# Delta rule and feed-forward of a two-layer block in one program block, and layer norms whose shift is taken off later

### What does this kernel compute?

```python
x = x + layernorm(delta_attention(layernorm(x)))      # gated delta rule, 2 x 1024 rows of 256, 16 heads of 128
x = x + layernorm(ffn(layernorm(x)))                  # h = silu(x Wg) * (x Wu), y = h Wd; weights are integers less 128, scaled
x = x + layernorm(attention(layernorm(x)))            # causal, 16 heads of 16, then a dense layer
x = x + layernorm(experts(layernorm(x)))              # 16 experts, the best four, and a shared one

def layernorm(x, eps=1e-5):
    m, v = mean(x), var(x)                            # of each row
    return (x - m) / sqrt(v + eps)
```

### What was edited?

The two blocks become one: each engine runs its delta rule and goes on with the feed-forward, with semaphores only. In the last three slots of the delta rule now stand: the load of the feed-forward's last two weight pieces and of X, the six weight conversions on ACT (`ff.make`), the statistics, merge and norm of the first four tiles, their transposes on PE, and the first three `up` and the first `down` of the feed-forward. For that, buffers of the delta rule, the feed-forward, the attention and the experts are laid over each other in one room of 64 KB per partition. The last state update of the delta rule, which nothing reads, is gone. The norm behind a layer adds `y * rstd` to X in one operation on DVE (`dve_merge`) instead of a DVE pass and a POOL addition; the left out `mean * rstd` is one number per row, which the next norm's own mean takes away, and which POOL takes off X at the end. The transposes of the second round, the values' banks and the order of the heads' operations are changed as well, and the output goes out tile by tile.

```diff
-    def dve_apply_y(self, dve, n):
+    def dve_merge(self, dve, n, loaded=None, count=16):
         nc, m = self.nc, self.size
-        dve.wait_ge(self.y_rstd, n - self.y_done + 1)
+        dve.wait_ge(self.y_rstd, self.yb + n + 1)
+        if loaded is not None:
+            dve.wait_ge(loaded, count)
         for j in range(m):
-            t = m * n + j
-            if t - m * self.y_done >= m:
-                dve.wait_ge(self.x_added, t - m * self.y_done - m + 1)
-            nc.vector.tensor_scalar(self.yn[:, j, :], self.Y(self.blocks[n][j]), self.mv[:, t, 0:1], self.rstd[:, t:t + 1],
-                                    ALU.subtract, ALU.mult).then_inc(self.y_normed, 1)
+            t, c = m * n + j, self.blocks[n][j]
+            nc.vector.scalar_tensor_tensor(self.X[:, c, :], self.Y(c), self.rstd[:, t:t + 1], self.X[:, c, :], ALU.mult, ALU.add).then_inc(self.x_added, 1)
...
+    def pool_shift(self, pool, n, first, to, done):
+        nc, m = self.nc, self.size
+        at = m * n + first
+        pool.wait_ge(self.y_rstd, self.yb + n + 1)
+        nc.gpsimd.tensor_tensor(to, self.mv[:, at:at + NO, 0], self.rstd[:, at:at + NO], ALU.mult).then_inc(done, 1)
...
-    def pool_y_add(self, pool, n):
-        nc, m = self.nc, self.size
-        for j in range(m):
-            t, c = m * n + j, self.blocks[n][j]
-            pool.wait_ge(self.y_normed, t - m * self.y_done + 1)
-            nc.gpsimd.tensor_tensor(self.X[:, c, :], self.X[:, c, :], self.yn[:, j, :], ALU.add).then_inc(self.x_added, 1)
...
-                sp.wait_ge(su_ready.sem, su_ready.after(BACK[1]))
-                for n, cs in enumerate(NORM_BLOCKS):
-                    sp.dma_start(X[:, cs[0]:cs[-1] + 1, :], A_input.rearrange("(c p) d -> p c d", p=P)[:, cs[0]:cs[-1] + 1, :]).then_inc(x_again[n], 16)
-                sp.wait_ge(out_ready.sem, out_ready.after(BACK[1]))
+                sp.wait_ge(qk_silu.sem, qk_silu.after(FRONT[1]))
+                sp.wait_ge(v_silu.sem, v_silu.after(FRONT[1]))
                 ffn.load(sp, 4)
                 ffn.load(sp, 5)
+                for n, cs in enumerate(NORM_BLOCKS):
+                    sp.wait_ge(su_ready.sem, su_ready.after(BACK[1] - 2 + n))
+                    sp.dma_start(X[:, cs[0]:cs[-1] + 1, :], A_input.rearrange("(c p) d -> p c d", p=P)[:, cs[0]:cs[-1] + 1, :]).then_inc(x_again[n], 16)
...
                 unit_diagonal(d + 2)
+                ff.n1.pool_y(pool, 0)
                 out_factors(d + 2)
-                pool.wait_ge(y_var, 1)
-                nc.gpsimd.tensor_tensor(y_rstd[:], y_rstd[:], half[:, 0:1].broadcast_to([P, len(first_tiles)]), ALU.pow).then_inc(y_inverted, 1)
+                ff.n1.pool_x(pool, 0)
                 out_factors(d + 3)
                 out_factors(d + 4)
-                pool.wait_ge(x_again[0], 16)
-                for t in first_tiles:
-                    pool.wait_ge(y_normed, t + 1)
-                    nc.gpsimd.tensor_tensor(X[:, t, :], X[:, t, :], Acc[:, t, :], ALU.add)
...
+                act.wait_ge(projected, PIECES * SLOTS)
                 for s in (d + 2, d + 3):
                     scale_qs(s)
                     copy_y(s)
...
                     copy_zt(s - 1)
                     copy_level(s, 4)
                     gate_to_silu(s)
+                    ff.make(act, 3 * (s - d - 2))
                     copy_level(s, 5)
+                    ff.make(act, 3 * (s - d - 2) + 1)
                     square_z(s)
+                    ff.make(act, 3 * (s - d - 2) + 2)
                     copy_level(s, 6)
+                ff.n1.act_lay(act, 0)
                 scale_qs(d + 4)
                 copy_y(d + 4)
                 scale_z(d + 3)
                 copy_zt(d + 3)
                 gate_to_silu(d + 4)
                 square_z(d + 4)
+                act.wait_ge(ffn.scales_loaded, 48)
+                ff.silu(act, 0)
                 scale_z(d + 4)
+                ff.silu(act, 1)
+                ff.cast_h(act, 0)
                 copy_zt(d + 4)
...
-                for s in (d + 2, d + 3):
-                    right_sides(s)
-                    weigh_y(s)
-                    update_state(s)
-                    sum_o(s)
-                    mask_level(s, 4)
-                    gate_o(s)
-                    mask_level(s, 5)
-                    add_out(s - 1)
-                    mask_level(s, 6)
-                    if s == d + 2:
-                        first_tiles_stats()
-                    else:
-                        first_tiles_norm()
+                s = d + 2
+                right_sides(s)
+                dve.wait_ge(out_added.sem, out_added.after(d))
+                ff.n1.dve_stats_y(dve, 0)
+                weigh_y(s)
+                update_state(s)
+                sum_o(s)
+                mask_level(s, 4)
+                gate_o(s)
+                mask_level(s, 5)
+                add_out(s - 1)
+                mask_level(s, 6)
+                ff.n1.dve_merge(dve, 0, x_again[0], 32)
+                ff.n1.dve_stats_x(dve, 0)
+                s = d + 3
+                right_sides(s)
+                weigh_y(s)
+                update_state(s)
+                sum_o(s)
+                mask_level(s, 4)
+                gate_o(s)
+                mask_level(s, 5)
+                dve.wait_ge(v_silu.sem, v_silu.after(FRONT[1]))
+                ff.n1.dve_norm_x(dve, 0)
+                add_out(s - 1)
+                mask_level(s, 6)
+                ff.n1.dve_rest(dve, 0)
                 right_sides(d + 4)
-                weigh_y(d + 4)
-                update_state(d + 4)
                 sum_o(d + 4)
+                gate_o(d + 4)
                 add_out(d + 3)
-                gate_o(d + 4)
+                ff.gated(dve, 0)
+                ff.gated(dve, 1)
                 add_out(d + 4)
...
+                pe.wait_ge(convolved, PIECES * SLOTS)
+                ff.n1.pe_turn(pe, 0, None, 0)
                 meet_state(d + 4)
                 solve_y(d + 4)
                 project_gate(d + 4)
-                state_of_y(d + 4)
                 outputs_of_y(d + 4)
                 turn_z(d + 3)
+                pe.wait_ge(*ff.n1.is_laid(4))
+                pe.wait_ge(ffn.made, 6)
+                ff.up(pe, 0)
                 output(d + 3)
+                pe.wait_ge(tx_copied.sem, tx_copied.after(d + 3))
+                ff.up(pe, 1)
+                ff.up(pe, 2)
                 turn_z(d + 4)
+                pe.wait_ge(gate_silu.sem, gate_silu.after(d + 4))
+                ff.down(pe, 0)
                 output(d + 4)
...
+    def make(self, act, i):
+        ffn = self.ffn
+        act.wait_ge(ffn.piece_loaded[i], 16)
+        self.nc.scalar.activation(ffn.Wr[:, i, :], ffn.raw(i), ACT.Copy, bias=-ZERO_POINT).then_inc(ffn.made, 1)
...
-                n1.pe_turn(pe, 0, None, 0)
-                pe.wait_ge(n1.laid, 4)
-                pe.wait_ge(ffn.made, 6)
-                for i in range(IT):
-                    up(0, i, i % 2)
-                    if i >= 2:
-                        down(0, i - 2)
-                n1.pe_turn(pe, 1, n1.laid, 2)
-                down(0, IT - 2)
-                down(0, IT - 1)
-                pe.wait_ge(n1.laid, 8)
-                for i in range(IT):
-                    up(1, i, i % 2)
-                    if i >= 2:
-                        down(1, i - 2)
-                    if i == 5:
-                        n2.pe_turn(pe, 0, n1.laid, 6)
-                down(1, IT - 2)
-                down(1, IT - 1)
+                for g in range(3, IT):
+                    ff.up(pe, g)
+                    ff.down(pe, g - 2)
+                n1.pe_turn(pe, 1, None, 0)
+                ff.down(pe, IT - 2)
+                ff.down(pe, IT - 1)
+                pe.wait_ge(*n1.is_laid(8))
+                for g in range(IT, 2 * IT):
+                    ff.up(pe, g)
+                    if g >= IT + 2:
+                        ff.down(pe, g - 2)
+                    if g == IT + 5:
+                        n2.pe_turn(pe, 0, n1.laid, n1.xt + 6)
+                ff.down(pe, 2 * IT - 2)
+                ff.down(pe, 2 * IT - 1)
                 pe.wait_ge(att.loaded, att.LOADED)
-                pe.wait_ge(n2.laid, 4)
-                for x in range(2):
-                    pe.wait_ge(h_ready, 2 * IT - 1 + x)
-                    queries_keys(x)
+                pe.wait_ge(*n2.is_laid(4))
+                pe.wait_ge(ff.h_ready, 2 * IT - 1)
+                queries_keys(0)
                 for j in range(4):
                     values(0, j)
-                n2.pe_turn(pe, 1, v_added, 2)
-                pe.wait_ge(n2.laid, 8)
+                pe.wait_ge(ff.h_ready, 2 * IT)
+                queries_keys(1)
+                n2.pe_turn(pe, 1, None, 0)
+                pe.wait_ge(*n2.is_laid(8))
                 for x in range(2, len(ITEMS)):
                     pe.wait_ge(rotated, x - 1)
                     queries_keys(x)
                 for j in range(4):
```

(159 more changed lines are left out.)

456 lines of the change are left out of this document (215 added, 241 removed).

### What did one profiled run look like?

How to read it: one execution, slowest core, us unless ns; L and a number is a source line. 1 busy time by engine, 2 the same in 40 slices (tenths; PEclk the granted TensorE clock), 3 DMA queues, 4 the chain that set the end, 5 groups by cost and what they waited for, 6 DMA issues and landing times. The chain is left out here.

```text
span 1077.7 us, 27941 instructions; the slowest of 8 cores (1067.8 to 1077.7 us)
## 1 busy us (share of the span) xinstructions
PE 936.2 (87%) x10044; PEld 767.5 (71%) x10044; DVE 687.3 (64%) x1802; ACT 670.6 (62%) x2005; POOL 516.6 (48%) x1423
## 2 busy tenths in 40 slices
PE   3788999999998999999899999989857887698697
PEld 2576887888887888888788888877745664344585
DVE  4766776777767677776677767754424545686444
ACT  2565778877888777878878787875434322475110
POOL 2545557755665756665776565656223441000100
PEclk8676999999999999999999999998877897699799
DMA  6202221122322121152211124212123003370600
GB/s 169 60 12 46 56 55 36 35 48 55 81 68 65 38 54 36 35 123 48 64 35 35 45 58 118 54 44 57 25 78 100 1 1 58 60 176 2 175 1 11
DMA packets 142689, 62.47 MB, mean 58 GB/s; under 512 B 62167, under 2 KB 137495, under 8 KB 142552
## 3 DMA queue, kind: packets, MB, share of 16 engines
q1 hardware_dynamic: 140104, 59.09, 22.9%
q10 hardware_dynamic: 2448, 1.60, 0.6%
HBM read 45.29 MB, written 11.27 MB: 52 GB/s over the span
## 5 line engine op out<-in xcount | busy, mean ns | idle before, releaser
L1058 DVE SCALAR_TENSOR_TENSOR dr_conv<-PS,dr_cw,dr_conv 128x256 f32<-128x256 f32 x576 | 276.7, 481 | 79.3 <-ACT dr_conv L799 68.6
L1327 PE MATMUL PS<-dr_Xh,dr_Wph 128*128 128x260 f32 x384 | 129.7, 338 | 10.4 <-DVE dr_conv L1058 10.4
L799 ACT ACTIVATE dr_conv<-PS,dr_cw 128x256 f32<-128x256 f32 x192 | 91.8, 478 | 71.2 <-PE PS L1327 66.8
L623 POOL TENSOR_TENSOR dr_Db<-dr_Db,dr_Dm 32x14 f32<-32x14 f32 (+6 forms) x448 | 114.3, 255 | 35.1
L619 POOL TENSOR_TENSOR dr_Dm<-dr_Db 32x14 f32<-32x14 f32 (+6 forms) x448 | 112.2, 251 | 30.1
L1327 PE MATMUL PS<-dr_Xl,dr_Wph 128*128 128x260 f32 x384 | 112.1, 292 | 0.0
L1327 PE MATMUL PS<-dr_Xh,dr_Wpl 128*128 128x260 f32 x384 | 111.5, 290 | 0.0
L607 POOL TENSOR_TENSOR dr_Qsq<-dr_QK 128x512 f32<-128x512 f32 x32 | 33.3, 1040 | 156.8 <-ACT dr_QK L810 149.9
L206 POOL TENSOR_TENSOR n_rstd<-n_rstd,half 128x4 f32<-128x4 f32 (+1 forms) x5 | 4.4, 884 | 180.0 <-DVE n_rstd L159 180.0
L1327 PEld LDWEIGHTS PS<-dr_Xh,dr_Wph 128*128 128x128 f32 x384 | 76.3, 199 | 16.1 <-issue 11.4
L1327 PEld LDWEIGHTS PS<-dr_Xl,dr_Wph 128*128 128x128 f32 x384 | 76.6, 200 | 0.2
(11 more groups left out here) (289 smaller groups left out, 2536.7 us busy)
## 6 DMA issues: line engine op xcount, KB each, us to landing
dr_am<-dr_AM SPq DMA_DIRECT2D x32, 256.0 KB, 2.2
dr_Tm<-dr_t SPq DMA_DIRECT2D x32, 256.0 KB, 3.0
dr_Xm<-dr_x SPq DMA_DIRECT2D x32, 256.0 KB, 3.6
ff_W<-in_L_W_qkv SPq DMA_DIRECT2D x18, 256.0 KB, 5.6
he_ks<-he_KX SPq DMA_DIRECT2D x32, 96.0 KB, 2.7
ex_W_rest<-in_w SPq DMA_DIRECT2D x12, 256.0 KB, 6.3
ff_W<-in_L_W_ab SPq DMA_DIRECT2D x8, 256.0 KB, 4.8
ff_W<-in_L_W_o SPq DMA_DIRECT2D x4, 512.0 KB, 7.9
```

The costliest lines, as they stand in the source:

```text
L623: nc.gpsimd.tensor_tensor(D[:, 0:k, k + 1:], D[:, 0:k, k + 1:], prod, ALU.add).then_inc(base_steps.sem, 1)
L799: nc.scalar.activation(conv[:, pair % 2, kind, u, :], bank[g % 2][:, 1:1 + 2 * P], ACT.Copy, scale=cw[:, pair // (NC // 2) % 2, kind, u, 0 ...
L1058: nc.vector.scalar_tensor_tensor(out, src[:, 1 + j:1 + j + 2 * P], cw[:, pair // (NC // 2) % 2, kind, u, j:j + 1], out, ALU.mult, ALU.add) ...
L1327: last = nc.tensor.matmul(bank[g % 2][:, 0:n], w[:, k, kind, u * DK:(u + 1) * DK], x[:, k, at:at + n], start=(i == 0), stop=(i == 3 * KD - 1))
```

### What were the times without the change?

| | before |
|---|---|
| time, median of 3 runs | 1082.59 us (1081.6 to 1085.32) |
| the profiled execution's own time | 1079.49 us |
| its span on the slowest core (all cores) | 1077.7 us (1067.8 to 1077.7) |
| PE busy | 936.2 us, 87% of the span |
| DVE busy | 687.3 us, 64% |
| ACT busy | 670.6 us, 62% |
| POOL busy | 516.6 us, 48% |
| mean granted PE clock, all cores | 0.926 to 0.937 |

### Did it help?

New time over old: 0.9829, so faster.

| | before | after |
|---|---|---|
| time, median | 1082.09 us (4 runs) | 1063.69 us (1061.7 to 1066.35, 4 runs) |
| ratio to the kernel before, 95% interval | | 0.9829 (0.9804 to 0.9854) |
| span of the profile, slowest core | 1077.7 us | 1059.8 us |
| PE busy in it | 936.2 us | 922.9 us |

What follows compares the result with a forecast made beforehand. The kernel was taken as mostly PE-bound (87% busy), but not where the change acts. Saving 22 us, less some 7, plus 1 back, nets 16; later savings bring about 23 us, so 1060 us, range 1050 to 1071.

Steps and rivals of the forecast that it cites:

- the moved work: Last slots of the delta rule: conversions on ACT, merge, statistics and rest on DVE, transposes on PE cost some 7 us.
- the boundary: From the delta rule's last output-side products to the third group's gate: 38.4 us become some 16 us, saving 22 us.
- the dropped update: Delta rule's end: leaving out the state update gives 1 us back against the cost in the last slots.
- half hidden: Weight conversions on ACT in the last slots: of their 5.79 us, half hides in ACT's waits.
- 3 at the heads: Behind the feed-forward: the merge saves an exposed DVE pass of 2.20 us and the POOL addition behind it, some 3 us.
- 1 to 2 in the dense layer's norm: Norm of the dense layer: the merge saves a DVE pass and a POOL addition, 1 to 2 us.
- 0.5 at the end: End of the kernel: a saving of 0.5 us, counted with the merge's.
- 1 to 2 in the transposes: Feed-forward's second round: doing its transposes in one go saves 1 to 2 us.
- 1 of clock: PE's granted clock: a warmer clock saves perhaps 1 us.
- The way to a slower time: Last three slots: conversions and norm ahead of ACT's and DVE's solve links, late loads into overlaid buffers; 1088 us, slower 0.04.

### Why the forecast of 1060 us was right, and where its terms were off

The forecast was 1060 us, in a range of 1050 to 1071; measured were 1063.7 us against 1082.1 before, ratio 0.9829 (0.9804 to 0.9854). The direction and the place of the gain were right, and one term was mis-sized: it left out a wait for a transfer. The gain is 1.7%; at a mark of 2% that counts as the same time, to which the forecast gave a chance of 0.03, against 0.93 for faster. In what follows, the slots `d + 2` to `d + 4` are the last three of the delta rule, and a step is the time from the end of the output products of y in one slot to that in the next. The third and the eighth gate are VectorE's last operation (`gated`) on the third and the eighth group of the feed-forward's first round, its two output scalings are `scale_y`, and the heads are the stage behind the second of these, up to attention's first score.

**The main cause: the joined blocks and the freer feed-forward rounds gave the gain, and the moved work netted nothing, since one wait for a transfer ate what it saved.** With the blocks joined, the norm, the conversions and the first groups behind the delta rule's last output and the merge behind the work of slot d+3, the kernel took 1062.1 us, ratio 0.9821 (0.9799 to 0.9842): the whole measured gain. About half of it is the boundary. There the stretch from the last slot's output products of y to the third gate of the feed-forward fell from 38.2 to 30.6 us. In it the first `up` comes 8.1 us earlier. The traces put 4.0 us of that to the meeting of the engines, behind which DVE's norm of the first tiles had to wait, 1.6 us to a last addition on DVE that comes earlier, and 2.4 us to the way from there to the `up`, where the norm's copies no longer stand behind the weight conversions on ACT. These parts, and the earlier load of the last weights that goes with them, were not undone one by one. The last step fell from 14.8 to 13.2 us; 1.0 us of it is there at the same granted clock of 1.00 (14.2 and 13.2 us), with the state update that nothing reads gone, as forecast. The other half lies behind the third gate, 2.0 us to the eighth gate and 3.0 us between the feed-forward's two output scalings above all (see below).

**What was moved into the last slots earned as much as it cost.** The forecast said that the boundary would give 22 us and that the moved work would cost 7 in the last three slots, with 1 back from the dropped update. The boundary gave 22.9 us (38.2 to 15.3). The slots cost 15.8 us: 12.2 in the step from slot d+2 to d+3 and 3.6 in the next. That term was the one that failed: 15.8 us where it had 6 net. It counted the operations that move and left out the transfer that one of them needs. Without that wait, in the run below with the transfer issued early, the two steps cost 4.2 us (15.3 to 16.1 and 14.8 to 18.2), so the work itself cost less than the 6 us; the wait was the 11.4 us between the two. That the total still came within 4 us of the forecast is in part luck: the stages behind the third gate gave 3 us more than forecast, and mostly not for the reasons named.

**The cost was one wait for a transfer.** The merge, which adds the delta rule's normed output to X, stands on DVE ahead of the recurrence's right sides. It waits 10.3 us (7.8 to 10.3 on the eight cores) for the reload of X, which SyncE issued at 764.66 us behind the last inverse's transfers and behind 1 MB of weights. With this one transfer issued ahead of the inverse and all else kept, the step fell from 27.5 to 16.1 us and the kernel took 1050.2 us, ratio 0.9708 (0.9688 to 0.9728). Issued only ahead of the weights it gave a step of 23.5 us and 1057.0 us. With the merge one slot later and the transfer as late as ever, the step was 15.3 us. So the transfer and the merge's place together make the wait; merge, statistics and conversions by themselves take 0.8 us of that step.

**The pieces of the move, one by one.** Norm, transposes and rest of the first four tiles in the slots save 8.2 us behind the last chunk (30.6 to 22.4) and cost 2.9 us in the step to d+4 (13.2 to 16.1), beside the 12 us of the step with the wait (15.3 to 27.4). The first three `up` and the first `down` between the chain's links save 5.6 us to the third gate and 2.3 us from there to the eighth; with them put behind the last output product the kernel took 1069.4 us instead of 1063.7. The weight conversions in the slots save nothing: 1069.9 us with them behind the last chunk, 1069.4 us with them in the slots, both with the groups late. The forecast held them to be half hidden, at about 3 us; they cost 2.2 us in the step to d+4. It missed that behind the last chunk they would be hidden as well, beside the last output product, so that moving them saves 1.5 us only.

**The merge and the rest.** Forecast were some 7.5 us: 3 at the heads and 1 to 2 in the dense layer's norm by the merge, 0.5 at the end, 1 to 2 in the transposes, 1 of clock. Measured are 10.5 us over all stages behind the third gate (4.3 + 0.4 + 2.5 + 1.0 + 1.2 - 0.3 + 1.4). The size was near, but most of it is not the merge's. With the merge undone for all norms behind the first, that is a pass on DVE and an addition on POOL again, the kernel took 1063.3 us, ratio 0.9836 (0.9799 to 0.9872), and its stages differ by 0.5 us at the eighth gate, by nothing between the scalings and by 0.8 us from the dense layer's sum to the end. PE's idle time shows more: without the merge it is 0.5 us longer to the eighth gate, 0.4 between the scalings, 0.9 at the heads and 0.9 in the dense layer's norm, together about 2.7 us, and a granted clock that was a little higher in that run hides part of it. The merge was forecast at 4 to 5 us in all, 3 at the heads; by these waits it is 2.7, 0.9 at the heads, and the kernel's time, known to some 4 us, doesn't show it. Of the feed-forward's rounds 2.3 us went with the early groups. For the rest the traces point at the transposes in one go: before, the norm had two rows of buffer, and its second half stood on DVE until PE had turned the first, 3.78 us here, and with four rows there is no such wait. DVE of before, then of after, in the second round (the wait stands in brackets):

```profile
864.55 0.74 DVE L195 TENSOR_SCALAR n_normed<-X,n_mv,n_rstd 128x256 f32<-128x256 f32 x2 [1.90 <-POOL n_rstd L219]
869.06 0.73 DVE L195 TENSOR_SCALAR n_normed<-X,n_mv,n_rstd 128x256 f32<-128x256 f32 x2 [3.78 <-PE PS L235]
```

```profile
851.80 2.44 DVE L207 TENSOR_SCALAR n_late<-X,n_mv,n_rstd 128x256 f32<-128x256 f32 x4 [2.10 <-POOL n_rstd L223]
```

PE's idle time between the scalings fell from 5.6 us (25.97 busy of 31.60, core 7) to 2.9 us (25.70 of 28.60, core 5) with that. Its wait between the two groups of transposes fell from 2.7 to 0.8 us in the first round and from 2.3 to 0.5 us in the second. The old buffers weren't put back alone, so this part is argued from the traces, not shown. At the granted clock there is little to find in these stages (0.96 and 0.98): on cores at 1.00 the stretch between the scalings was 30.6 us before and 28.2 us after. At the heads the stage is 1.0 us shorter, with 3.1 us more idle time of PE and 4.1 us less busy time at a granted clock of 0.83 instead of 0.77; what the new order of operations and what the clock did there is not separated.

**The way to a slower time** was named as ACT's and DVE's program order ahead of the solve chain, with late loads into overlaid buffers, at 1088 us. This happened in one place, with one load, and it cost 11 us and not the whole gain. The diff showed it: in SyncE's program the reload stands behind the last inverse and behind two weight loads, and in DVE's program its first user stands ahead of the recurrence's next link.

### What carries over to other kernels?

Work that is moved into a dependent chain brings its inputs with it: for each moved operation, find the transfer that it waits for, and where that stands in the issuing engine's program. Here all moves together were worth 12 us (1062.1 to 1050.2), but only once one DMA issue was moved too, and nothing before that. Joining two blocks pays what the meeting kept waiting, here about 4 us by the traces, and the order of the operations around it decides the rest; the join should be timed alone first, which no run here does. An addition taken off an engine that isn't the bottleneck can be worth little: here fourteen additions on POOL, each with a DVE pass in place of the merge, cost PE 2.7 us of waits, and the kernel took 1063.3 us with them and 1063.7 us without.

### What was not expected of the hardware?

A transfer of 512 KB, issued by SyncE, landed in 3.7 to 4.4 us when issued by itself, in 5.1 to 6.8 us just ahead of two weight pieces of 512 KB, and in 7.1 to 9.2 us just behind them (eight cores each, medians 3.9, 5.7 and 7.9 us). The Trainium skill, "DMA: Bandwidth & Descriptors", section "Two DMAs through the same engine are not ordered", says that descriptors within one queue of a DMA engine start in order; the traces agree, as on all eight cores X landed ahead of the weights when issued ahead of them and after them when issued behind, 2.2 us later after its issue. The same page's section "Issuing engines are not separate DMA queues" says that transfers run on the same 16 DMA engines whichever engine starts them; no run here issued X from another engine.

Six conversions on ACT, 5.8 us together, changed the kernel's time by half a us, within the intervals, when they were moved out of slots that were thought to hide them: the place behind ACT's last copy of the delta rule hid them about as well. Before, in the place behind the meeting, the norm's copies stood behind them.
